# Quad loads moved from SyncE's queue to GpSimd's in the last expert layer, and inputs of two batches asked for one block earlier

### What does this kernel compute?

```python
x = x + jnp.tanh(g_xattn[0]) * _L0_xattn_ref(_layernorm(x), ctx_1024, mask_BxS2_bk0, ...)
x = x + jnp.tanh(g_ffn[0]) * _L0_ffn_ref(_layernorm(x), ...)          # fake-quantised linear layer
x = x + jnp.tanh(g_xattn[1]) * _L1_xattn_ref(_layernorm(x), ctx_1024, mask_BxSxS2_if1, ...)
x = x + jnp.tanh(g_ffn[1]) * _L1_ffn_ref(_layernorm(x), ...)          # 8 experts, 2 per token
x = x + jnp.tanh(g_xattn[2]) * _L2_xattn_ref(ctx_1024, _layernorm(x), ...)
x = x + jnp.tanh(g_ffn[2]) * _L2_ffn_ref(_layernorm(x), ...)          # attention, then 8 experts
x = x + jnp.tanh(g_xattn[3]) * _L3_xattn_ref(_layernorm(x), ctx_1024, mask_BxS2_bk0, ...)
x = x + jnp.tanh(g_ffn[3]) * _L3_ffn_ref(_layernorm(x), ...)
# _L3_ffn_ref, E = 64, K = 6, HIDDEN = 128, INTER = 64
shared = silu(x @ sg_w.T) * (x @ su_w.T) @ sd_w.T
scores = sigmoid(x @ gate_w.T) + gate_bias          # best 4 of 8 groups, then best 6 experts
h = silu(einsum('th,eih->eti', x, eg_w)) * einsum('th,eih->eti', x, eu_w)
routed = einsum('eti,ehi,te->th', h, ed_w, comb)
```

### What was edited?

In the pages of the last expert layer the loads of quads 3 to 27 are issued by GpSimd, each when its buffer has been read, with semaphores of their own; the stores stay on SyncE, which now issues nothing else there. The inputs of batches 2 and 3 are asked for in the first block, behind the first matrices, into parts of tiles (lg, lge, comb) that are free there; one of them waits until the weights whose place it takes have been read, and the stores that clear the sorted rows come behind it. GpSimd subtracts the last row from the first matrices of the 8 experts in one piece at step 12, where they were spread over the steps 20 to 27.

```diff
@@ -312,6 +312,12 @@
                        big_f=part(wide_2, 0, [P, T, 512]), kblk1=part(wide_2, 2048, [P, H1, K]), vo1=part(wide_2, 2560, [P, 4, D]),
                        qt_f=xnt, pt_f=part(ysb_flat, 0, [P, 2, 512]), y1_f=y1s[0], vblk1=part(wide_2, 3072, [P, H1, K]),
                        mask1=part(ysb_flat, 0, [P, T, K]).bitcast(I32))
+        def next_inputs(n):
+            return dict(ctx_tok=lg[0:K, 2 * n:2 * n + 2, :].rearrange("p t e -> p (t e)"), ctx_t=lge[:, n, 0:K],
+                        mask0=lge[:, n, K:2 * K].bitcast(I32),
+                        mask1=comb[:, 2 * n:2 * n + 2, :].rearrange("p t (h k) -> p (t h) k", h=2).bitcast(I32))
+
+        front_3, front_4 = dict(front_1, **next_inputs(0)), dict(front_2, **next_inputs(1))
         w_at = front_tail + FRONT_SMALL
         front_w2 = record(stats=part(region_a, w_at, [P, T, 6]), mv=part(region_a, w_at + 24, [P, T, 2]),
                           rstd=part(region_a, w_at + 32, [P, T]), rtmp=part(region_a, w_at + 36, [P, T]),
@@ -642,10 +648,9 @@
                 nc.gpsimd.tensor_scalar(wg2[:, :, :], wg2[:, :, :], wl2[:, 0:1], None, ALU.mult)
                 nc.gpsimd.tensor_scalar(wu2[:, :, :], wu2[:, :, :], wl2[:, 0:1], None, ALU.mult)
                 nc.gpsimd.tensor_scalar(sgu2[:, :, :], sgu2[:, :, :], wl2[:, 0:1], None, ALU.mult)
+                yield 12
+                pool.wait_ge(s.w1_in, 16 * 2 * E8)
                 for e in range(E8):
-                    yield 20 + e
-                    if e == 0:
-                        pool.wait_ge(s.w1_in, 16 * 2 * E8)
                     nc.gpsimd.tensor_tensor(w1[:, e, 0:F1], w1[:, e, 0:F1], last_row(e), ALU.subtract)
 
             return record(tensor=tensor, vector=vector, scalar=scalar, gpsimd=gpsimd)
@@ -2847,13 +2852,14 @@
 
             return record(tensor=tensor, vector=vector, scalar=scalar, gpsimd=gpsimd)
 
-        SPARSE_3 = ("in_0", "in_1", "in_2", "up_in", "down_in", "xt", "xtc", "up", "silu", "hu", "hm", "th", "thc", "dn", "yc", *AHEAD)
+        SPARSE_3 = ("in_0", "in_1", "in_2", "soft_0", "soft_1", "soft_2", "up_in", "down_in", "xt", "xtc", "up", "silu", "hu", "hm", "th", "thc", "dn", "yc", *AHEAD)
         LATE_3 = ("out_0", "out_1", "out_2", "xd")
 
-        def load_pages_3(sp, s, q):
+        def load_pages_3(eng, s, q):
             lo = 4 * P * q
-            sp.dma_start(page_rows3[:, q % 3, :, :],
-                         sorted_3[lo:lo + 4 * P, :].rearrange("(j p) d -> p j d", p=P)).then_inc((s.in_0, s.in_1, s.in_2)[q % 3], 16)
+            landed = (s.in_0, s.in_1, s.in_2) if q < 3 else (s.soft_0, s.soft_1, s.soft_2)
+            eng.dma_start(page_rows3[:, q % 3, :, :],
+                          sorted_3[lo:lo + 4 * P, :].rearrange("(j p) d -> p j d", p=P)).then_inc(landed[q % 3], 16)
 
         def pages_3(s, s_late):
 
@@ -2873,14 +2879,7 @@
                 return bank(4 + q % 2)
 
             def sync(sp):
-                for q in range(QUADS_3):
-                    if q >= 3:
-                        sp.wait_ge(s.xt, q - 2)
-                        load_pages_3(sp, s, q)
-                    n = q - DOWN_LAG - 1
-                    if n >= 0:
-                        store_rows(sp, n)
-                for n in range(QUADS_3 - DOWN_LAG - 1, QUADS_3):
+                for n in range(QUADS_3):
                     store_rows(sp, n)
 
             def store_rows(sp, n):
@@ -2892,7 +2891,10 @@
                 owners = {}
 
                 def turn_rows(q):
-                    pe.wait_ge((s.in_0, s.in_1, s.in_2)[q % 3], 16 * (q // 3 + 1))
+                    if q < 3:
+                        pe.wait_ge((s.in_0, s.in_1, s.in_2)[q], 16)
+                    else:
+                        pe.wait_ge((s.soft_0, s.soft_1, s.soft_2)[q % 3], 16 * (q // 3))
                     if q >= 4:
                         pe.wait_ge(s.thc, q - 3)
                     for j in range(4):
@@ -3011,7 +3013,10 @@
                     yield k
 
             def gpsimd(pool):
-                yield 0
+                for q in range(3, QUADS_3):
+                    pool.wait_ge(s.xt, q - 2)
+                    load_pages_3(nc.gpsimd, s, q)
+                    yield 4 * (q - 4)
 
             return record(sync=sync, tensor=tensor, vector=vector, scalar=scalar, gpsimd=gpsimd)
 
@@ -3086,6 +3091,10 @@
                 load_inputs(sp, sg, 1, front_2)
                 load_other_weights(sp, s0)
                 load_first_matrices(sp, s0)
+                sf_next = sems(1 - k % 2, FRONT)
+                load_inputs(sp, sf_next, 2, front_3)
+                sp.wait_ge(s0.kv_products, 2)
+                load_inputs(sp, sems(1 - k % 2, FRONT, sf_next), 3, front_4)
                 clear_sorted(sp, s0)
                 sp.wait_ge(s0.rows_out, 32)
             block_of(k, sync, front(sf, 0, bank(0), front_1, set_f), [setup(s0), front(sg, 1, bank(3), front_2, front_w2)])
@@ -3097,10 +3106,6 @@
             sr = sems(k % 2, ROUTE_1, sg)
             sw = sems(k % 2, ("table_in",), sr)
             s_pages = sems(1 - k % 2, PAGES_1)
-
-            def first_loads(sp):
-                load_inputs(sp, sf, 2, front_1)
-                load_inputs(sp, sg, 3, front_2)
 
             def sync(sp):
                 sp.wait_ge(sf.inputs, 5 * 16)
@@ -3114,8 +3119,8 @@
                 sp.wait_ge(scattered_1[0], 16 * K1 * GT)
                 for q in range(3):
                     load_pages(sp, s_pages, q)
-            block_of(k, sync, front(sf, 2, bank(0), front_1, set_f),
-                     [front(sg, 3, bank(1), front_2, front_w2), route_1(sr, 0, bank(2), lambda n: 2 * n, 4)], first_loads)
+            block_of(k, sync, front(sf, 2, bank(0), front_3, set_f),
+                     [front(sg, 3, bank(1), front_4, front_w2), route_1(sr, 0, bank(2), lambda n: 2 * n, 4)])
 
         def moe_1_pages():
             k = next_block()
```

### What does the profiler show before the change?

One profiled execution on the slowest core, in us unless ns is written; L12 is line 12 of the kernel. 1 busy time (PEld: TensorE's weight loads), 2 busy tenths in 40 slices (PEclk: granted clock), 3 DMA queues, 4 the chain that ended last, 5 costly groups with the idle time before them and its releaser, 6 DMA issues. The chain is left out here.

```text
span 1879.7 us, 30972 instructions
## 1 busy us (share of the span) xinstructions
PE 1614.8 (86%) x10175; PEld 1106.4 (59%) x10175; DVE 1171.0 (62%) x3120; ACT 772.6 (41%) x1974; POOL 848.6 (45%) x1075
## 2 busy tenths in 40 slices
PE   6755699899999999998999978699899996776699
PEld 4544477557756577564775645456577565555556
DVE  6957569767566577564784754677477473332357
ACT  2321244356446465373661742222366274222222
POOL 3441744357565386571874730127266471000072
PEclk8866799999999999999999979799999998877899
DMA  9010122100000500000000010144000004222253
GB/s 332 17 28 1 39 88 77 35 6 7 1 1 2 164 8 1 1 1 2 11 1 1 2 46 1 51 150 134 12 1 1 18 2 157 68 59 65 80 156 116
DMA packets 79564, 91.34 MB, mean 49 GB/s; under 512 B 10872, under 2 KB 57592, under 8 KB 78480
## 3 DMA queue, kind: packets, MB, share of 16 engines
q1 hardware_dynamic: 74288, 78.86, 13.6%
q0 software_dynamic: 5120, 10.50, 1.9%
HBM read 69.14 MB, written 27.66 MB: 51 GB/s over the span
## 5 line engine op out<-in xcount | busy, mean ns | idle before, releaser
L1672 POOL TENSOR_TENSOR rows<-rows,rinv 128x512 f32<-128x512 f32 x192 | 198.7, 1063 | 117.2 <-DVE rinv L1912 117.2
L1836 ACT ACTIVATE rows<-psum,nmax 128x512 f32<-128x512 f32 x192 | 130.0, 683 | 122.1 <-DVE nmax L1905 122.0
L2021 POOL TENSOR_TENSOR rows<-rows,rinv 128x128 f32<-128x128 f32 (+2 forms) x192 | 127.4, 685 | 77.9 <-DVE rinv L2190 77.9
L1904 DVE TENSOR_REDUCE lg<-psum 128x2 f32<-128x1024 f32 x128 | 155.7, 1216 | 3.2
L2185 DVE TENSOR_REDUCE nmax<-psum 128x1 f32<-128x128 f32 (+3 forms) x256 | 113.6, 485 | 42.7 <-PE psum L2067 41.7
L1916 DVE COPY turned<-psum 128x512 f32<-128x512 f32 x128 | 88.2, 689 | 80.3 <-PE psum L1732 79.3
L1720 PE MATMUL psum<-region_a,region_b 64*128 64x256 f32 x1024 | 130.6, 391 | 6.0 <-ACT rows L1836 2.9
L1753 PE MATMUL psum<-turned,region_a 128*64 128x256 f32 x1024 | 124.6, 385 | 0.4
L2064 PE MATMUL psum<-region_a,region_b 64*128 64x128 f32 (+2 forms) x896 | 107.2, 353 | 9.8 <-ACT rows L2137 3.7
L1720 PEld LDWEIGHTS psum<-region_a,region_b 64*128 64x128 f32 x1024 | 92.8, 186 | 28.9 <-ACT rows L1836 7.7
L1732 PEld LDWEIGHTS psum<-weights,rows 128*128 128x128 f32 x768 | 82.0, 140 | 44.9 <-issue 20.7
(11 more groups left out here) (853 smaller groups left out, 4040.5 us busy)
## 6 DMA issues: line engine op xcount, KB each, us to landing
pt<-gates SPq DMA_DIRECT2D x64, 128.0 KB
ysb<-gates SPq DMA_DIRECT2D x64, 128.0 KB
weights<-sorted SPq DMA_DIRECT2D x28, 256.0 KB, 3.2
made<-weights SPq DMA_DIRECT2D x28, 256.0 KB, 2.4
sorted<-sorted SPq DMA_DIRECT2D x4, 1536.0 KB, 13.5
region_a<-in_eg SPq DMA_DIRECT2D x16, 256.0 KB, 4.3
region_a<-in_eu SPq DMA_DIRECT2D x16, 256.0 KB, 3.6
region_c<-in_weights SPq DMA_DIRECT2D x16, 256.0 KB, 5.7
```

The costliest lines, as they stand in the source:

```text
L1672: nc.gpsimd.tensor_tensor(row(u, j), row(u, j), rinv[:, 2 * u + j:2 * u + j + 1].broadcast_to([P, S]), ALU.mult).then_inc(s.pn, 1)
L1836: nc.scalar.activation(row(u, j), s_bank(u, j), ACT.Exp, bias=nmax[:, 2 * u + j:2 * u + j + 1], accum_out=sum_column(u // T, u % T, j)).th ...
L1904: link(nc.vector.tensor_reduce(maxima(u // T)[:, both(u), 0], both_scores(u), AX.X, ALU.max, negate=True))
L2021: nc.gpsimd.tensor_tensor(head, head, rinv[:, 2 * u + j:2 * u + j + 1].broadcast_to([P, keys(u)]), ALU.mult).then_inc(s.pn, 1)
```

### How long did it take before?

| | |
|---|---|
| time, median of 3 runs | 1887.72 us (1884.27 to 1894.0) |
| profiled execution, its own time | 1881.52 us |
| its span | 1879.7 us |
| mean granted TensorE clock over the span | 0.929 |
| busy: TensorE, VectorE, ScalarE, GpSimd | 1614.8, 1171.0, 772.6, 848.6 us |
| first and last turning of a quad's rows (L2899) start at | 1569.0 and 1773.4 us, 28 quads of 4 matmuls |
| loads of quads (weights<-sorted), issue to landing, median | 3.2 us, 28 of 256 KB |
| stores of quads (made<-weights), issue to landing, median | 2.4 us, 28 of 256 KB |

### What happened to the run time?

The kernel now needs 3.9% less time.

The changed kernel took 1813.11 us (median of 4, 1808.53 to 1823.68) against 1887.58 us (4 runs) before. The ratio is 0.9609, with a 95% interval of 0.9559 to 0.966: 74 us or 3.9% faster. The profiled execution's span is 1806.4 us, 73.3 us shorter than before.

What follows compares the result with a forecast made beforehand. TensorE was taken to set the pace in the last expert layer's pages, starved of rows. Pages 47 + 10 - 8, about 49 us, plus 7 at the seam: 56 us from 1887.7, so 1832 us, range 1812 to 1862.

Steps and rivals of the forecast that it cites:

- The feared way to the other side: Pages: asking through GpSimd takes about 9 us per quad, 38 us more over 27 quads, kernel near 1919 us; slower 0.04.
- The step on the waits for rows: Last expert layer's pages: a load behind an older quad's store starves TensorE; nearly all of 47.4 us of waits should go.
- the sum of waits that go and busy time that shrinks: Pages: 47 us of waits plus 10 us of matmul time, less 8 us given back, about 49 us gained.
- the wrong premise: Last expert layer's pages: TensorE sets the pace and starves for a quad's rows.
- The clock's term: Pages: with gaps closed, the clock granted at 0.80 in the starved stretch improves, 10 us less matmul time.
- The give-back: Pages: the paced attention block beside them has less time between steps; about 8 us lost to TensorE's waits on its results.
- The seam: Between the first two blocks: inputs asked for a block earlier end TensorE's 9.06 us wait, about 7 us gain after turnover.
- the subtraction: First block, GpSimd: moved earlier, it frees VectorE's four normalisations but meets its quantisation chain; zero, give or take 4 us.
- The pages: Last expert layer: loads moved to GpSimd's queue, gated only by the buffer, gain about 49 us.

### Why was the prediction right, and which terms were mis-sized?

The prediction said 1832 us (1812 to 1862) and faster with 0.91. The kernel took 1813.1 us, 3.9% less, at the lower edge of the range: 74 us of gain where 56 were forecast.

**The main cause.** The gain comes from the moment at which a quad's load is issued. In the kernel before, the load stood in SyncE's stream behind a store of an older quad's sums. VectorE copied these sums only behind work on products that TensorE did after the latest turning, although the buffer for the load had long been free. This made a closed loop of 7.02 us per undisturbed quad: turning, last page's products of the quad before, ScalarE, VectorE, store, load, turning. With the load issued ahead of that store a quad of this kind takes 3.67 us. The 28 quads fell from 204.4 to 140.9 us. With the pages' part alone the quads took 139.9 us and the kernel was 65 us faster (ratio 0.9654, 0.9631 to 0.9677). The loads held on GpSimd's queue until the old moment brought the waits for rows back, 58.1 us, and a kernel of 1884.8 us in one run. The loads left on SyncE's queue but put two stores earlier left no wait for rows and gave 1812.2 us. So the second queue was not what helped. The Trainium skill ("Trainium Kernel Development and Optimization", Key Constraints) says that DMAs of all issuing queues run on the same 16 engines and that several issuing engines only save issue time. The runs agree: a quad's load took 3.4 us to land from GpSimd and 3.3 us from SyncE, and the quads were no longer with one queue (131.0 us) than with two (140.9 us). The feared way to the other side, some 9 us for each load asked for through GpSimd, did not come: such an issue took 0.75 us.

**The step on the waits for rows held.** It said that nearly all of the 47.4 us would go. They went to zero. It named the right cause, a load behind a store, and the old buffers were indeed free: the load waited for no buffer. But it called TensorE the one that sets the pace. That was wrong: with TensorE's gaps filled by extra matmuls, the granted clock rose to 0.93 and the real matmuls were busy 27.6 us less, and the kernel stayed where it was (ratio 1.0003, 0.9988 to 1.0018). Before the change the loop set the pace. Now that it is gone TensorE comes nearest to setting it: in an undisturbed quad of 3.67 us it is busy for 3.18 us and waits for ScalarE in the rest. So the sum of waits that go and busy time that shrinks is right as an account of the changed kernel, but a faster clock alone would have earned none of it. That the wrong premise did not spoil the sum is luck in part: the sum used it only for the kernel after the change, where it nearly holds.

**The clock's term was mis-sized.** It was put at 10 us. TensorE's busy time over the quads fell from 136.2 to 113.5 us for the same work, 22.7 us, as the granted clock rose from 0.79 to 0.88. Its two levels are 1.2 and 2.4 GHz, so at 0.79 a good part of the stretch had run at the lower one. The engine had stood still for some 2 us in 22 of the 28 quads (47.4 us over 22 waits). The Trainium skill ("TensorE: Matmul & The Clock Gate", What's actually happening) says that the array is throttled by default and that activity releases it; the run with filled gaps agrees, since its clock rose with nothing else improved.

**The give-back was of the right size and for a partly other reason.** 8 us were set aside for TensorE's waits on the attention block beside the pages. Idle time fell by 40.8 us where 47.4 us of waits went, so 6.6 us came back. Of these 5.4 us are two waits for normalised rows and 2.0 us are longer waits for ScalarE's copy of the hidden values (11.5 us before, 13.5 us after), less 1.4 us of a shorter wait for the experts' matrices. As for the two waits, their cause is not the shorter distance between steps: GpSimd's stream stood at a load that waited for a turning, with the side block's root of the variance behind it. With the hand-over moved by two quads both waits were gone and the quads took 131.3 us, 9.6 us less, partly through the clock (0.92 instead of 0.88).

**The seam held, the subtraction did not come out even.** 7 us were forecast for asking the inputs of the second block one block earlier. TensorE's wait from its last matmul of the first block to its first of the second fell from 9.06 us to 1.29 us, 7.8 us. The subtraction in one piece was put at zero, give or take 4 us; it costs about 3 us. From a fixed point in the first block to TensorE's last matmul there it takes 69.8 to 70.2 us in four traces with the subtraction in one piece, and 65.3 to 69.1 us, 67.1 in the mean, in four with it spread. It meets VectorE's quantisation chain, as was feared, whose operations grow from 0.43 to 1.37 us beside it; the normalisations that it left fell from 4.95 to 1.11 us, but VectorE's busy time in the stretch rose by 3.2 us in all. The early inputs and the subtraction together give 4.6 us (76.1 us became 71.4 us from that point to the first matmul of the second block).

**How near the forecast came, and by what.** The pages were put at 49 us and gave 63.5 us in the traces, the early inputs and the subtraction at 7 us and gave 4.6 us. Most of the pages' miss is the clock's term, 22.7 us for the 10 that were put down; it alone nearly used up the lower half of the range, whose end the time cleared by 1.1 us.

**What stays open.** The traces of before and after differ by 9.7 us ahead of the quads, 5 us more than the early inputs and the subtraction give. (Over many runs there may be no such gap: 65 us for the pages' part alone and 4.6 us make 70 us, and the measured gain has an interval of 64 to 83 us.) The traces show where such differences arise, in stretches whose code was not touched and at another granted clock. The kernel with the pages' part alone reached its first quad 14.6 us later than the one before, and 8.2 us of that are one group of matmuls near 1130 us that ran for 9.5 us at a clock of 1.00 in one trace and for 17.7 us at 0.52 in the other. Of the 5 us between before and after, 1.6 us arose near 855 us, where 20 us read a clock of 0.91 before and 1.00 after, and 1.4 us in the second block (0.69 and 0.73). No run shows why the clock is granted in the one execution and not in the other.

### What carries over to other kernels?

When an engine waits for a load, follow the load back to what stood ahead of it in its issuing engine's stream; if that is a store which itself waits for work done on the last load, the period is a loop of latencies, and a higher clock of TensorE didn't shorten it here. Moving the load ahead in the same stream gave as much as another queue. If it moves to an engine that also computes, its wait now stands in that engine's order of work: hand over to the other work first, as long as the load still has its lead.

### What did the runs show of the hardware that was not expected?

A higher granted clock was worth nothing where a loop through DMA set the pace: 0.93 instead of 0.79 over the quads, 307 instead of 347 ns for the matmuls of the first expert product, and 205.0 instead of 204.4 us for the quads. And the same 9.5 us of closely packed matmuls took 17.7 us in another execution, at a granted clock of 0.52 instead of 1.00, with no change of code ahead of it.

VectorE's elementwise operations on SBUF were held up by GpSimd's 128x512 subtractions to about the length of one of them (1.37 us against 0.43 us alone; a subtraction takes 1.27 us). The Trainium skill ("SBUF — State Buffer", SBUF: two separate sides) calls the pair of ports that the two engines share "an exclusive lock, not a bandwidth split", held for the whole instruction, against VectorE's operations in a two-port mode or with two inputs in SBUF; by that rule, the trace agrees. Even VectorE's operations on 16 columns, 0.17 us alone, took 0.97 to 1.2 us there, so short VectorE operations lose the most for their length beside long GpSimd ones. Not all were held: a reciprocal on 16 columns took 0.25 us beside the subtractions as alone.

Issuing a 256 KB load of 512-byte rows occupies GpSimd for 0.75 us. It cost nothing that shows where GpSimd had no other work: 131.3 us for the quads with it, 131.0 us without.
